# A four-stage kernel: loads and fills reordered, the routing stage in a new instruction order with its inverse root begun on GpSimd, and the experts moved into the routing block

### What does this kernel compute?

```python
x = x + attention(layernorm(x))         # 16 heads of 8, softmax
x = x + gated_recurrence(layernorm(x))  # a scan over the 16 sequences
x = x + linear_attention(layernorm(x))  # rotary q and k, elu+1 features, 16 heads
x = x + mixture(layernorm(x))           # 16 experts, the best 2 of each token, hidden 256, gelu
```

### What was edited?

Attention: the loads of `X` are split so that sequences 4 and up, and the weights that are needed later, are issued at the end of iteration -1; the middle pieces of the split q and k are written after the row of maxima; the third buffers' fills move from iteration 0 to iteration -1, and `bv` has a semaphore of its own. Routing: every engine's iteration is in another order, and the pipeline is one sequence deeper on PE and ACT (6 in place of 5). GpSimd adds epsilon and takes the power -0.5 for the inverse root, DVE does one Newton round and the shift (4 instructions in place of 13), and `rot` moves from GpSimd to DVE. On DVE the statistics for the first of the two norms come last in an iteration, and the root of the sequence before is finished in the middle. Experts: its instructions follow the routing's in the same block; its PSUM banks, `xT`, `y` and `yb` are parts of earlier buffers, the gelu table is loaded by a one-column activation ahead of the padding, and all last sums are on DVE.

```diff
-            sp.dma_start(X[:, 4:2 * B, :], xv[:, 4:2 * B, :]).then_inc(x_in[2].sem, 16)
-            sp.dma_start(bo[:, :], t["bout"].partition_broadcast(P)).then_inc(w_in.sem, 16)
-            sp.dma_start(Wout[:, :], t["Wout"]).then_inc(w_in.sem, 16)
...
-            sp.dma_start(c_start[:, :], t["in_c"]).then_inc(w_in.sem, 16)
+            sp.dma_start(X[:, 4:8, :], xv[:, 4:8, :]).then_inc(x_in[2].sem, 16)
+
+            def later_loads():
+                sp.dma_start(X[:, 8:2 * B, :], xv[:, 8:2 * B, :]).then_inc(x_in[3].sem, 16)
...
+                sp.dma_start(c_start[:, :], t["in_c"]).then_inc(w_in.sem, 16)
...
                     write_parts(b, q, 1, ((1, 0, 5, 6), (0, 0, 0, 3)))
-                    write_parts(b, q, 3, ((1, 0, 3, 5), (0, 1, 3, 5)))
                 if active(n, 1):
 
                     sp.wait_ge(maxT_s.sem, maxT_s.at(n - 1))
                     sp.dma_start(max_rows.rearrange("i h t -> (i h) t"), maxT[:, :]).then_inc(maxrow_out.sem, 16)
                 if active(n, -1):
+                    write_parts(n + 1, (r + 1) % RING, 3, ((1, 0, 3, 5), (0, 1, 3, 5)))
                     write_parts(n + 1, (r + 1) % RING, 4, ((1, 0, 0, 3), (0, 2, 5, 6)))
                 if active(n, 1):
 
...
+                if at(n, -1):
+                    later_loads()
                 steady(sp, t)
...
 
-                        if s == 5 and at(n, q - 2):
+                        if s == 5 and at(n, (-2, -1, -1)[q]):
...
-        def pipeline(eng, iteration):
-            for n in range(PEEL):
+        def pipeline(eng, iteration, deepest):
+
+            peel = deepest + PAIR
+            rounds = (B - peel) // PAIR
+            for n in range(peel):
                 iteration(n, n % PAIR)
-            with eng.Fori(0, (B - 1 - PEEL) // PAIR, 1) as k:
+            with eng.Fori(0, rounds, 1) as k:
                 for c in range(PAIR):
-                    iteration(k * PAIR + (PEEL + c), (PEEL + c) % PAIR)
-            for n in range(B - 1, LAST):
+                    iteration(k * PAIR + (peel + c), (peel + c) % PAIR)
+            for n in range(peel + rounds * PAIR, B + deepest):
                 iteration(n, n % PAIR)
...
+            def root_power(m, q):
+
+                if not (active(m, 0) or active(m, 3)):
+                    return
+                if active(m, 0):
+                    pool.wait_ge(st3.sem, st3.at(m))
+                if active(m, 3):
+                    pool.wait_ge(st4.sem, st4.at(m - 3))
+                if active(m, PAIR):
+                    pool.wait_ge(nm3.sem, nm3.at(m - PAIR))
+                if active(m, 3 + PAIR):
+                    pool.wait_ge(nm4.sem, nm4.at(m - 3 - PAIR))
+                steady(pool, t)
+                pool.tensor_scalar(root[q][:, 3, :], mv[q][:, :, 1], EPS, None, ALU.add).then_inc(power_s.sem, 1)
+                pool.wait_ge(power_s.sem, power_s.at(m, 1))
+                pool.tensor_tensor(root[q][:, 0, :], root[q][:, 3, :], t["power"][:, :], ALU.pow).then_inc(power_s.sem, 1)
...
+                    scatter(o, 0, 0)
+                if active(n, 5):
+                    scatter(o, 0, 1)
+                root_power(n, r)
+                if active(n, 5):
+                    scatter(o, 1, 0)
+                if active(n, 5):
+                    scatter(o, 1, 1)
...
-                if active(n, 1):
-                    b = n - 1
-                    pool.wait_ge(t_s.sem, t_s.at(b))
-                    if el_s.due(b - PAIR):
-                        pool.wait_ge(el_s.sem, el_s.at(b - PAIR))
-                    pool.tensor_tensor(rot[o][:, :, :], t1[:, :, :], t2[:, :, :], ALU.add).then_inc(rot_s.sem, 1)
-
-            pipeline(pool, iteration)
...
+            pipeline(pool, iteration, 5)
+            then["pool"](pool)
...
-            def root_step(m, r, step):
+            def root_step(m, q, step):
...
-                y, u, shift, v = (root[r][:, j, :] for j in range(4))
...
                 if step == 0:
-
...
+                    dve.wait_ge(power_s.sem, power_s.at(m))
+                    dve.tensor_tensor(u, y, y, ALU.mult).then_inc(nw.sem, 1)
...
+                    if step == 1:
+                        dve.scalar_tensor_tensor(out=u, in0=u, scalar=-0.5, in1=v, op0=ALU.mult, op1=ALU.mult).then_inc(nw.sem, 1)
+                    elif step == 2:
+                        dve.scalar_tensor_tensor(out=y, in0=u, scalar=1.5, in1=y, op0=ALU.add, op1=ALU.mult).then_inc(nw.sem, 1)
                     else:
-                        dve.wait_ge(sd.sem, sd.at(m))
-                    if newton % 3 == 0:
-                        dve.tensor_tensor(u, y, y, ALU.mult).then_inc(nw.sem, 1)
-                    elif newton % 3 == 1:
-                        dve.scalar_tensor_tensor(out=u, in0=u, scalar=-0.5, in1=v, op0=ALU.mult, op1=ALU.mult).then_inc(nw.sem, 1)
-                    else:
-                        dve.scalar_tensor_tensor(out=y, in0=u, scalar=1.5, in1=y, op0=ALU.add, op1=ALU.mult).then_inc(nw.sem, 1)
-                else:
-
-                    dve.wait_ge(nw.sem, nw.at(m, 3 * NEWTON))
-                    dve.scalar_tensor_tensor(out=shift, in0=mv[r][:, :, 0], scalar=-1.0, in1=y, op0=ALU.mult, op1=ALU.mult).then_inc(nw.sem, 1)
+                        dve.scalar_tensor_tensor(out=shift, in0=mv[q][:, :, 0], scalar=-1.0, in1=y, op0=ALU.mult, op1=ALU.mult).then_inc(nw.sem, 1)
...
+                    dve.scalar_tensor_tensor(out=feat[o][:, :, :], in0=ex[:, :, :], scalar=1.0, in1=rl[:, :, :], op0=ALU.min, op1=ALU.add)\
+                        .then_inc(feat_s.sem, 1)
...
+                    dve.tensor_tensor(t1[:, :, :], qkp, w["cosf"][:, :, :], ALU.mult).then_inc(t_s.sem, 1)
...
+                        dve.bn_stats(stats4[r][:, i, :], X[:, 2 * b + i, :]).then_inc(st4.sem, 1)
...
+                        dve.bn_aggr(mv[o][:, TT + i, :], stats4[r][:, i, :]).then_inc(st4.sem, 1)
...
+                    halves = [x.rearrange("p i (g a d) -> p i g a d", a=2, d=HD // 2)
+                              for x in (p_qkv[:, :].rearrange("p (i c) -> p i c", i=TT)[:, :, 0:2 * D], t2[:, :, :], w["sinf"][:, :, :])]
+                    dve.tensor_tensor(halves[1][:, :, :, 0, :], halves[0][:, :, :, 1, :], halves[2][:, :, :, 0, :], ALU.mult)\
+                        .then_inc(t_s.sem, 1)
+                root_step(n - 1, o, 0)
+                root_step(n - 1, o, 1)
...
+                root_step(n - 1, o, 2)
...
+                root_step(n - 1, o, 3)
...
-                    b = n - 4
-                    if at(n, 4):
+                    dve.wait_ge(t_s.sem, t_s.at(b))
+                    if el_s.due(b - PAIR):
+                        dve.wait_ge(el_s.sem, el_s.at(b - PAIR))
+                    dve.tensor_tensor(rot[r][:, :, :], t1[:, :, :], t2[:, :, :], ALU.add).then_inc(rot_s.sem, 1)
...
+                    dve.tensor_tensor(place[:, :, :], ranks, wide(nup[o][:, :].rearrange("p (o e) -> p o e", o=1), [P, TT, E]), ALU.add)\
...
+                        dve.bn_stats(stats3[r][:, i, :], X[:, 2 * b + i, :]).then_inc(st3.sem, 1)
...
+                        dve.bn_aggr(mv[r][:, i, :], stats3[r][:, i, :]).then_inc(st3.sem, 1)
...
+            pipeline(dve, iteration, 5)
             plan_tiles(dve)
+            then["dve"](dve)
...
+            pipeline(act, iteration, 6)
+            act.wait_ge(fill_set.sem, fill_set.at(0))
+            act.activation(warm[:, :], w["fill"][:, 0:1], ACT.Gelu)
             fill_pads(act, 1)
+            then["act"](act)
...
-        POOL_SUMS = (2, 6)
...
+    xT = [t["XN2T"][:, r, :] for r in range(R3)]
...
+    y = [t["XN2T"][:, R3 + r, :].rearrange("p (h d) -> p h d", h=2) for r in range(R3)]
+    NB = 4
+    yb = [own[i][:, :, :].rearrange("p h c -> p (h c)")[:, 0:NB * TOP * D].rearrange("p (n c) -> p n c", n=NB) for i in range(2 * B // NB)]
...
+        pipeline(dve, step)
+        for c in range(2 * B // NB):
+            sl = X[:, c * NB:(c + 1) * NB, :]
+            dve.wait_ge(yb_in[c].sem, yb_in[c].at(0))
+            dve.tensor_tensor(sl, sl, yb[c][:, :, 0:D], ALU.add).then_inc(sum_s.sem, 1)
+            dve.wait_ge(sum_s.sem, sum_s.at(c, 1))
+            dve.tensor_tensor(sl, sl, yb[c][:, :, D:2 * D], ALU.add).then_inc(sum_s.sem, 1)
```

More of the change, by code:

```diff
@@ L961, in _ @@
             fill_pads(sp, 0)
+            then["sp"](sp)
         @block.gpsimd
         def _(pool):
[L965 to L969, removed]
             pool.wait_ge(w["loaded"].sem, w["loaded"].at(0))
@@ L1470, in _ @@
+            pipeline(pe, iteration, 6)
             pe.wait_ge(plan.sem, plan.at(0, PLAN_STEPS))
@@ new lines, in tmp @@
+    def tmp(name, shape, dt=F32):
+        return scope.enter_context(nc.sbuf_tensor(name, shape, dt))
+    w, X, ident, disp, back = t["w2"], t["X"], t["ident"], t["disp"], t["back"]
+    count = t["count"]
+    R3 = 8
+    NP = TILES // 2
+    tablei = t["tablei"]
+    rows = [tmp(f"rows{r}", [P, 2, ROW]) for r in range(R3)]
+    xT = [t["XN2T"][:, r, :] for r in range(R3)]
```

(138 more changed lines are left out.)

817 lines of the change are left out of this document (328 added, 489 removed).

### What does the profiler show before the change?

How to read it: one execution, slowest core, us unless ns; L and a number is a source line. 1 busy time by engine, 2 the same in 40 slices (tenths; PEclk the granted TensorE clock), 3 DMA queues, 4 the chain that set the end, 5 groups by cost and what they waited for, 6 DMA issues and landing times. The chain is left out here.

```text
span 695.5 us, 15466 instructions
## 1 busy us (share of the span) xinstructions
PE 509.3 (73%) x4146; PEld 345.8 (50%) x4146; DVE 460.8 (66%) x1410; ACT 354.2 (51%) x764; POOL 387.9 (56%) x674
## 2 busy tenths in 40 slices
PE   1357899999999999886576776767664089899900
PEld 0123555555555655444355555545442089788800
DVE  4376888788888878532467978787975346555506
ACT  1006777777777777772135454544442056555500
POOL 4454677777777773332302655554655337777753
PEclk9999999999999999998677888887875589999965
DMA  5734453333333442000610000000000333333228
GB/s 151 180 71 123 116 138 95 95 96 95 94 105 96 112 106 57 4 1 1 210 38 2 31 21 27 19 27 19 27 28 27 88 84 96 96 95 96 76 69 303
DMA packets 63692, 55.92 MB, mean 80 GB/s; under 512 B 8445, under 2 KB 56210, under 8 KB 63634
## 3 DMA queue, kind: packets, MB, share of 16 engines
q1 hardware_dynamic: 57586, 46.03, 25.0%
q0 software_dynamic: 4608, 8.47, 3.7%
q10 hardware_dynamic: 1440, 0.73, 0.4%
HBM read 30.53 MB, written 25.71 MB: 81 GB/s over the span
## 5 line engine op out<-in xcount | busy, mean ns | idle before, releaser
L419 DVE TENSOR_REDUCE negmax<-p_dve 128x4 f32<-128x1024 f32 x128 | 155.9, 1220 | 47.3 <-PE p_dve L609 45.4
L512 ACT ACTIVATE probs<-p_exp 128x1024 f32<-128x1024 f32 x128 | 130.8, 1022 | 28.6 <-PE p_exp L586 28.1
L1561 POOL DMA_INDIRECT back<-y,rows x80 | 82.5, 1031 | 42.0 <-issue 22.2
L1015 POOL DMA_INDIRECT disp<-pay,pos x64 | 63.9, 999 | 59.4 <-DVE pos L1121 32.4
L600 PE MATMUL p_out<-probs,V 128*32 128x256 f32 x1024 | 68.5, 385 | 0.0
L609 PE MATMUL p_dve<-KS,QS 61*128 61x256 bf16 x512 | 52.4, 286 | 17.3 <-DVE negmax L419 13.4
L1645 ACT ACTIVATE hid<-p_hid,own 128x128 f32<-128x128 f32 x160 | 45.8, 369 | 23.7 <-PE p_hid L1672 18.9
L586 PE MATMUL p_exp<-QS,KS 64*128 64x256 bf16 x512 | 50.7, 277 | 8.6 <-ACT probs L512 4.8
L1615 DVE COPY own<-expert 128x514 f32 x80 | 37.3, 466 | 18.4 <-issue 18.3
L1685 PE MATMUL p_y<-own,hid 128*128 128x128 f32 x320 | 48.8, 288 | 0.0
L1672 PE MATMUL p_hid<-xT,own 128*128 128x128 f32 x320 | 44.9, 285 | 0.0
(11 more groups left out here) (234 smaller groups left out, 1272.6 us busy)
## 6 DMA issues: line engine op xcount, KB each, us to landing
scratch<-part SPq DMA_DIRECT2D x32, 192.0 KB, 2.1
KS<-scratch SPq DMA_DIRECT2D x32, 192.0 KB, 3.2
QS<-scratch SPq DMA_DIRECT2D x32, 192.0 KB, 4.4
rows<-disp SPq DMA_DIRECT2D x80, 65.0 KB, 1.8
scratch<-part SPq DMA_DIRECT2D x32, 128.0 KB, 1.9
yb<-back SPq DMA_DIRECT2D x8, 512.0 KB, 6.5
expert<-in_W_dram SPq DMA_DIRECT2D x1, 2064.0 KB, 8.9
scratch<-part SPq DMA_DIRECT2D x32, 64.0 KB, 1.9
```

The source lines that it names most:

```text
L419: dve.tensor_reduce(negmax[q][:, i, :, 2 * hp:2 * hp + 2], p_dve[buf][:, :].rearrange("p (v w k) -> p v w k", v=HALF, k=S), AX.X, ALU.max, ...
L512: act.activation(probs[s % 4][:, :, :, :].rearrange("p v w q -> p (v w q)"), p_exp[:, :], ACT.Exp)\
L1015: pool.indirect_dma_start(out=disp, out_offset=bass.IndirectOffsetOnAxis(ap=pos[o][:, i, k:k + 1], axis=0), in_=pay[o][:, k, i, :], in_off ...
L1561: pool.indirect_dma_start(out=back, out_offset=bass.IndirectOffsetOnAxis(ap=rows[r][:, h, D + 1:ROW].bitcast(U32), axis=0), in_=y[r][:, h, :],
```

### How long did it take before?

| what | before |
|---|---|
| time, median of 3 runs (lowest, highest) | 699.03 us (695.77, 699.55) |
| profiled execution: time, span | 697.24 us, 695.5 us |
| busy over the span: PE, DVE, POOL, ACT | 509.3, 460.8, 387.9, 354.2 us |
| 420 to 440 us, in the routing: busy PE, DVE, POOL, ACT; granted clock | 13.50, 16.09, 10.14, 10.19 us of 20; 0.75 |
| POOL `rot` (L1043), mean of 16 | 1.264 us |
| POOL scatter to the regions (L1015), mean of 64 | 0.999 us |
| POOL power in the first block (L69), one | 0.73 us |
| DVE, third set of fills (L476 to L480) | 32.99 to 36.23 us |
| last plan instruction on DVE (L935); first product input on PE (L1662) | 547.80; 557.70 us |
| last DMA issue of the padding to its landing, SyncE | 551.73 to 553.94 us |
| ScalarE's table load ahead of the first gelu | 1.28 us, at 560.85 us |

### What was expected?

The prediction took VectorE's work and idle hops to set the routing round; 30 us from routing (36 less 6 for the drain), 4 from the fill and 2 from the experts' start sum to 36 us, so 663 us, between 646 and 685.

### Did it help?

Faster: a run takes 4.1% less time than it did.

| what | before | after |
|---|---|---|
| time, median (lowest, highest) | 698.43 us (695.77, 700.22) | 669.53 us (667.63, 671.14) |
| ratio to before, 95% interval | | 0.9589 [0.9567, 0.961] |
| span of the profiled execution | 695.5 us | 667.6 us |
| busy over the span: PE, DVE, POOL, ACT | 509.3, 460.8, 387.9, 354.2 us | 501.1, 434.2, 394.0, 351.8 us |
| last attention cell on DVE | 329.43 us | 327.59 us |

The change takes 28.9 us off the median. In the two profiles 23.7 of 27.9 us go in the routing; 1.8 us are there when attention ends, 1.1 us are gained where the routing starts, and 1.9 us in the last sums. The stretch from the last position to the first product takes as long as before (15.3 and 15.1 us), and the one from there to the first sum is 0.9 us longer (120.0 and 120.9 us).

What follows compares the result with a forecast made beforehand.

Steps and rivals of the forecast that it cites:

- VectorE sets the round: Routing: VectorE's work, about 9.4 us for each sequence, and hops leaving it idle 2.3 us set the 11.65 us round.
- the nine small instructions: Routing: nine root instructions of about 0.16 us each leave VectorE, taking some 1.4 us off its work.
- The round: Routing: VectorE loses net about 1.8 us; with part of the idle time hidden, a round takes about 9.4 us.
- The two instructions that GpSimd's `rot` had held up: Routing, VectorE: `hot` and the shift fall from 0.88 and 0.59 us to 0.22 and 0.14, giving back 1.1 us.
- The power: Routing: a power of 0.73 us on GpSimd, counted with its four scatters and the residual.
- The drain: Routing's end: the deeper pipeline costs about 6 us, leaving 30 of the 36 us gained over 16 sequences.
- The fill: Before the first maxima: 4.57 us of bias load and 3.2 us of fills leave the path in part, gaining 4 us.
- The start of the experts: Start of the experts: without the block's end and with the gelu table loaded early, it gains 2 us.
- The final sums: End of the kernel: these sums, like the expert rounds, are held by scatters and DMA and stay as they were.
- The way to the other side: Routing: waits around GpSimd's power keep rounds at 11.7 us or more; with added round and later loads, about 704; slower: 0.07.

### Why was the prediction right, and which terms were off?

The forecast was 663 us, 36 us faster; 669.53 us, 28.9 us faster, were measured.

**The main cause.** A round of the routing fell from 11.60 to 10.05 us, because the start of the inverse root (epsilon, an integer guess and two Newton rounds, nine dependent instructions on VectorE) became one addition and one power on GpSimd, in an order that is built around it. With the whole root put back on VectorE in the new order the kernel took 693.87 us: against this, the power is worth 24.3 us. With only the rotary sum `rot` put back on GpSimd it took 677.76 us, so that part is worth 8.2 us. The parts overlap and aren't to be added up. The moved work alone, in the old order, took 686.10 us and 13.6 us off the routing; with the moved work in place the new order takes another 10.1 us off it. So the moved work frees VectorE, and the new order keeps that from turning into waits. In numbers for one round: the work alone took 1.5 us off VectorE's busy time and gave 0.6 us back as idle time; both together took off 1.3 us busy and 0.2 us idle. All the old work in the new order made the kernel slower, 711.79 us, with 1.4 us more of idle time in a round. That loss isn't the order's alone: two root instructions lay beside GpSimd's additions there and took 0.50 to 0.57 and 0.98 us in most rounds, in place of some 0.15. TensorE's granted clock rose as well, from 0.75 to 0.91 between 420 and 440 us; no run holds it equal, so its share of the gain stays open. With the whole root on VectorE a round took 10.91 to 11.04 us at 0.93 to 1.00 and 11.89 to 12.17 us at 0.78 to 0.81, and the changed kernel has rounds of 9.77 and 9.66 us at 1.00, so at the same granted clock about 1.2 us of the difference is left.

**VectorE sets the round: right, but its work alone doesn't tell the price.** The prediction took VectorE's work and the hops that leave it idle as the limit. VectorE is the fullest engine after the change too, 16.29 of 20 us. But a root instruction also costs what waits for the root. With the whole root on VectorE one round took 6.5 us from the cosine product (of q and k with the rotary cosines) to the finished root, with the power 4.6 us. From 390 to 480 us TensorE waited 22.6 us for the norm that needs the root, against 12.8 us with the power, and 5 of 8 cosine products waited for their q and k product, against 2 of 9. So the nine small instructions cost more than the 1.4 us that they are busy, since the root waits also for the other VectorE instructions that lie between them. In that run they were spread over VectorE's list, and one of the root's instructions was held up in nearly every round beside a GpSimd addition (0.50 to 0.57 in place of 0.155 us); all of them in a row behind the statistics was not tried.

**The round: 9.4 us forecast, 10.05 measured; this is the mis-sized term.** The forecast took net 1.8 us off VectorE and left it about 1.8 us idle. The idle time came out right (1.86 us), partly by luck: 0.7 us of it is the wait for the power, which the sum didn't have. The work fell by only 1.3 us. The two instructions that GpSimd's `rot` had held up did recover, 0.88 to 0.217 us and 0.59 to 0.161 us, as foreseen. Not foreseen was that another takes their place: the product `mine`, by which a token's place is picked, now falls beside GpSimd's residual addition and takes 0.587 us in place of 0.225. The Trainium skill's page "SBUF — State Buffer", section "Who interferes with whom", says that a VectorE instruction with two inputs in SBUF and a GpSimd instruction that reads SBUF exclude each other, and that the later one waits. The trace agrees in kind: `mine` starts at 450.40 us while the residual runs from 450.17 to 450.85 and ends only at 450.93, and the one-input reciprocal at 450.31 us keeps its 0.17 us.

**The power.** The forecast priced it at 0.73 us, from its 128x2 form in the first block, and its sum counted it only as work of GpSimd. On 128x4 it takes 1.041 us, and VectorE waits for it about 0.7 us in each round. With an addition (0.199 us) in its place, which leaves out the power and keeps every other instruction, the kernel took 658.25 us, 13 us less by its ratio, and the round was 9.42 us. Before that, the wait for the power was VectorE's largest in the routing (6.0 us from 390 to 480 us; the next is 2.2). The way by which it acts isn't split further: the power delays both VectorE's next step and GpSimd's own third and fourth scatters, and no run tells the two apart. The chain of waits of the changed kernel from 400 to 480 us goes more through GpSimd's scatters and power (16.1 and 7.3%) than through the q and k product (8.9%).

**The drain: 6 us forecast, about 1 us measured.** The forecast took 6 us off because the pipeline is one sequence deeper and so takes longer to empty. The routing takes 210.1 us before and 186.4 us after; less 16 rounds, 24.5 and 25.6 us are left for its start and end. By this reckoning one more sequence in flight costs about 1 us here. That error and the mis-sized round partly offset each other, which is luck: the routing gave 23.7 us of the 30 forecast.

**The fill: 4 us forecast, 2.3 us measured, not settled.** The forecast counted that the bias load and 3.2 us of fills leave the path to the first row maxima. With the whole old first block the ratio was higher by 0.0033 (2.3 us), with overlapping intervals. In the profiles the changed kernel's lead over before was 5.07 us at about 60 us; then TensorE waited 3.7 us for the row of maxima, against 1.1 us with the old block, with four scratch writes (3.53 us) now before its load on the SyncE queue. In two other profiles with the new block these writes took 2.02 us and the wait was 2.3 and 1.3 us.

**The start of the experts: 2 us forecast, almost none measured.** The forecast was for the block's end that falls away and the gelu table loaded early. From the routing's last position to the experts' first product 15.3 us pass before and 15.1 us after. The gelu table is loaded at 514.80 us, 46 us earlier than before, but the first gelu moves by 26.68 us and the first product by 26.89 us, the same: the product waits for its rows from DRAM (a wait of 10.82 us ends on that transfer, 11.04 us before). So the load had been off the path.

**Two gains that were not named.** The routing's first product on TensorE waits 3.06 in place of 4.19 us for GpSimd, as GpSimd's fills of zeros now come behind what that product needs: 1.1 us. The final sums, which the forecast left as they were, gain 1.9 us: with two of eight on GpSimd, VectorE's own took 0.86 and 1.01 us each on average, and now all take 0.69 us.

**The way to the other side** was that the power waits on GpSimd between scatters and VectorE waits for it, so that the round stays at 11.7 us or more, at 704 us. The wait is there, 0.7 us in a round, but the way to the finished root is still 1.9 us shorter (4.6 against 6.5 us) than with the whole root on VectorE.

### What carries over to other kernels?

Price a move between engines twice, once as busy time and once as length of the way that other engines wait for: nine small instructions with 1.4 us of work, spread over VectorE's list, cost 24 us over 16 rounds in the new order, a lower granted clock included, and the 0.84 us by which one power is longer than an addition still hold 13 us. When two-input additions move between VectorE and GpSimd, look at which instructions will lie beside them afterwards, as the hold-up moves on with them. An order and a division of work that fit each other can't be judged one at a time: here the moved work alone gave 13 us, the new kernel with all the old work lost 13 us, and both gave 29 us. And look in such a run at which instructions its hold-ups fall on before you put its time down to the order.

### What did the runs show of the hardware that was not expected?

The power on GpSimd grows with its width: 0.716 us on 128x2 (mean of 32) and 1.041 us on 128x4, where an addition takes 0.199 us. The hold-up works in both directions: GpSimd's `gap` on 128x2 takes 0.513 us on average (0.64 us when it starts at 449.13 us, beside VectorE's `rot` from 449.04 to 449.72), and 0.205 us when `rot` is on GpSimd. The end of attention varies between profiles of kernels whose first block is the same: with the new block the last cell starts at 327.59 us in the changed kernel, at 325.45 us with all the old work put back and at 331.29 us with `rot` on GpSimd; with the old block it lies between 329.25 and 332.37 us. Differences of some 2 us there aren't to be read from single profiles.
